# Grouped attention: the product of values and probabilities as three float32r passes, one step later

**Profiler page.** The page is one execution under the profiler, slowest core; times in us unless marked ns, Lnnn a source line. Parts: engine busy times, 40 slices in busy tenths (PEclk is TensorE's granted clock), DMA queues, the critical chain, the costliest instruction groups (busy, mean ns, idle before and its releaser), DMA issues. The chain is left out here.

```text
span 1396.9 us, 16940 instructions
## 1 busy us (share of the span) xinstructions
PE 1260.3 (90%) x5528; PEld 883.3 (63%) x5528; DVE 927.6 (66%) x1623; ACT 425.8 (30%) x1107; POOL 503.8 (36%) x451
## 2 busy tenths in 40 slices
PE   5995789889999999999999999759999799788986
PEld 4852486467777777777777777546788455344443
DVE  5249775477677767777767777645555588565885
ACT  4132302113323233232332323336231344203443
POOL 3212554454443434444344342103111024443550
PEclk9998998999999999999999999979999999987998
DMA  5000013010100101010100100032000300000001
GB/s 220 0 0 0 1 36 139 23 46 31 33 29 31 30 30 31 29 38 23 38 30 23 38 23 1 0 147 97 0 0 1 124 1 1 0 0 0 1 1 60
DMA packets 21207, 47.36 MB, mean 34 GB/s; under 512 B 3937, under 2 KB 4706, under 8 KB 19618
## 3 DMA queue, kind: packets, MB, share of 16 engines
q1 hardware_dynamic: 21154, 46.69, 9.8%
HBM read 44.59 MB, written 2.10 MB: 33 GB/s over the span
## 5 line engine op out<-in xcount | busy, mean ns | idle before, releaser
L779 POOL TENSOR_TENSOR a_qT<-a_turned 128x512 f32<-128x512 f32 x64 | 81.5, 1273 | 271.2 <-DVE a_turned L998 271.2
L937 ACT ACTIVATE a_prob<-ps,a_bias 128x128 f32<-128x128 f32 x256 | 90.4, 365 | 174.8 <-DVE a_bias L1027 174.8
L39 PE MATMUL ps<-a_wo,a_oT 128*128 (+1 forms) x256 | 112.6, 440 | 10.7 <-DVE a_oT L51 10.7
L1020 DVE COPY_PREDICATED ps<-a_hidden,a_fill 128x512 f32<-128x512 int32 x64 | 71.7, 1120 | 66.1 <-issue 65.5
L39 PE MATMUL ps<-a_xT,a_wq 128*128 128x512 f32 x256 | 112.1, 438 | 0.2 <-DVE a_xT L51 0.2
L41 PE MATMUL ps<-a_wo,a_oT 128*128 (+1 forms) x256 | 102.3, 400 | 0.0
L41 PE MATMUL ps<-a_xT,a_wq 128*128 128x512 f32 x256 | 101.7, 397 | 0.0
L40 PE MATMUL ps<-a_xT,a_wq 128*128 128x512 f32 x256 | 101.7, 397 | 0.0
L40 PE MATMUL ps<-a_wo,a_oT 128*128 (+1 forms) x256 | 101.3, 396 | 0.0
L879 PEld LDWEIGHTS ps<-a_kT,a_qT 128*128 128x128 f32 x512 | 66.5, 193 | 41.4 <-issue 38.7
L121 POOL TENSOR_SCALAR varpe<-meanvar 128x1 f32<-128x1 f32 x64 | 28.8, 450 | 163.9 <-DVE meanvar L116 163.9
(11 more groups left out here) (308 smaller groups left out, 3069.6 us busy)
## 6 DMA issues: line engine op xcount, KB each, us to landing
a_piece<-in_a_wq SPq DMA_DIRECT2D x32, 256.0 KB, 2.6
a_piece<-in_a_wo SPq DMA_DIRECT2D x32, 256.0 KB, 3.0
f_whole<-in_f_w SPq DMA_DIRECT2D x6, 1024.0 KB, 5.4
ctxT<-in_ctxT SPq DMA_DIRECT2D x2, 1024.0 KB, 7.8
x<-in_x SPq DMA_DIRECT2D x8, 256.0 KB, 11.4
f_w<-in_f_w SPq DMA_DIRECT2D x2, 1024.0 KB, 7.5
a_wk<-in_a_wk SPq DMA_DIRECT2D x8, 256.0 KB, 2.7
a_wv<-in_a_wv SPq DMA_DIRECT2D x1, 2048.0 KB, 12.9
```

The costliest lines, as they stand in the source:

```text
L39: nc.tensor.matmul(out, weights[HI], moving[HI], start=first, stop=False)
L779: nc.gpsimd.tensor_tensor(dst, turned[:, slot, 0, :], turned[:, slot, 1, :], ALU.add)\
L937: nc.scalar.activation(prob[:, slot, h, :], ps[:, S_BANK, h * P:(h + 1) * P], ACT.Exp, bias=bias[:, slot, h:h + 1], scale=scale, accum_out ...
L1020: nc.vector.copy_predicated(scores, hidden[:, b, :].unsqueeze(1).to_broadcast([P, R, P]), fill[:, :].unsqueeze(1).to_broadcast([P, R, P])) ...
```

**Timings so far.**

| | before |
|---|---|
| median time (3 runs, 1399.3 to 1403.81) | 1403.54 us |
| span of the profiled execution | 1396.9 us |
| TensorE busy over the span | 1260.3 us (90%) |
| VectorE, ScalarE, GpSimd busy | 927.6, 425.8, 503.8 us |
| granted TensorE clock, mean of the span | 0.960 |
| window 340 to 840 us, inside the attention loop: TensorE busy in each 100 us | 99.22 to 99.54 us |
| the same, granted clock | 1.00 |
| the same, VectorE busy in each 100 us | 70.76 to 72.34 us |
| window 840 to 940 us, with the end of the loop: TensorE busy, clock | 77.21 us, 0.89 |

**Task.**

```python
def _L1_xattn_ref(query, key, value, position_ids, src_mask, Wq, Wk, Wv, Wo):
    ...
    q = (query @ Wq).reshape(nb, q_len, H, D).transpose(0, 2, 1, 3)
    k = (key @ Wk).reshape(nb, q_len, KVH, D).transpose(0, 2, 1, 3)
    v = (value @ Wv).reshape(nb, q_len, KVH, D).transpose(0, 2, 1, 3)
    ...
    q = q * cos + _rotate_half(q) * sin
    k = k * cos + _rotate_half(k) * sin
    k = jnp.repeat(k, GROUPS, axis=1)
    v = jnp.repeat(v, GROUPS, axis=1)
    scores = jnp.einsum('bhqd,bhkd->bhqk', q, k) / jnp.sqrt(jnp.float32(D))
    mask = src_mask[:, None]
    scores = jnp.where(mask == 0, jnp.float32(-1000000000.0), scores)
    attn = jax.nn.softmax(scores, axis=-1)
    x = jnp.einsum('bhqk,bhkd->bhqd', attn, v)
    x = x.transpose(0, 2, 1, 3).reshape(nb, q_len, H * D)
    return x @ Wo
```

**Change tried.** The values and the transposed probabilities are each kept as a high and a low float32r part. ScalarE still copies them out of PSUM, which now gives the high part, and VectorE subtracts it from PSUM for the low part. The product of step t-1 becomes three single passes and is issued on TensorE behind the scores of step t; ScalarE copies its result behind the exponentials and the copy of values of step t. The mask is turned in place, which frees the room of one tile, and ten names of loads share semaphores of earlier loads.

```diff
--- before.py
+++ after.py
@@ -22,6 +22,11 @@
 HI, LO = 0, 1
+SHARED = {"f1_gw": "x0", "f1_small": "x1", "f1_b2": "x2", "f2_bias": "x3", "a2_table": "ctxT0", "a2_ahead": "ctxT1",
+          "a2_ctx": "a0_w1", "f2_w": "a0_w0", "a3_consts": "a0_v", "f3_consts": "a0_w2"}
 def after_first(eng, sem, value):
@@ -100,6 +105,7 @@
     def load(self, eng, name, dst, src):
+        name = SHARED.get(name, name)
         if name not in self.loaded:
             self.loaded[name] = [self.sem(f"{name}_loaded"), 0]
         sem, _ = self.loaded[name]
@@ -108,7 +114,7 @@
     def arrived(self, eng, name):
-        eng.wait_ge(*self.loaded[name])
+        eng.wait_ge(*self.loaded[SHARED.get(name, name)])
     def row_stats(self, dve, link, b):
@@ -694,7 +700,7 @@
     wk_loaded, piece_loaded = a["wk_loaded"], a["piece_loaded"]
     QK_BANK, V_BANK, S_BANK, PT_BANK, OT_BANK, Y_BANK = 0, 2, 3, 4, 5, 6
     with ExitStack() as ctx:
-        hidden = k.sb(ctx, "a1_hidden", [P, NB, P], I32)
+        hidden = mask
         fill = k.sb(ctx, "a1_fill", [P, P])
         gate = k.sb(ctx, "a1_gate", [P, 1])
         wq = k.sb(ctx, "a1_wq", [P, 2, R, C, HD], F32R)
@@ -702,21 +708,21 @@
         xT = k.sb(ctx, "a1_xT", [P, 2, C, TOK], F32R)
         qT = k.sb(ctx, "a1_qT", [P, R, TOK])
         kT = k.sb(ctx, "a1_kT", [P, TOK])
-        v = k.sb(ctx, "a1_v", [P, NB, HD])
+        v = k.sb(ctx, "a1_v", [P, 2, NB, HD], F32R)
         turned = k.sb(ctx, "a1_turned", [P, 2, 2, HALF])
         negmax = k.sb(ctx, "a1_negmax", [P, 2, R])
         bias = k.sb(ctx, "a1_bias", [P, 2, R])
         total = k.sb(ctx, "a1_total", [P, 2, R])
         inv = k.sb(ctx, "a1_inv", [P, 2, R])
         prob = k.sb(ctx, "a1_prob", [P, 2, R, P])
-        probT = k.sb(ctx, "a1_probT", [P, 2, R * P])
+        probT = k.sb(ctx, "a1_probT", [P, 2, 2, R * P], F32R)
         oT = k.sb(ctx, "a1_oT", [P, 2, 2, R * P], F32R)
         wo = k.sb(ctx, "a1_wo", [P, 2, 2, R, D], F32R)
         S = {n: k.sem("a1_" + n) for n in (
             "qk_ready",
             "turned", "rotated", "v_ready", "v_copied", "s_ready", "bias_ready", "exp_ready", "prob_ready",
             "pt_ready", "pt_copied", "ot_ready", "ot_copied", "y_ready", "y_added",
-            "split", "low_ready")}
+            "split", "low_ready", "v_high", "pt_high")}
         block = ctx.enter_context(nc.Block())
         def rotation(half, h):
@@ -879,6 +885,8 @@
                     last = nc.tensor.matmul(ps[:, S_BANK, h * P:(h + 1) * P], qT[:, h, b * P:(b + 1) * P],
                                             kT[:, b * P:(b + 1) * P], start=True, stop=True)
                 last.then_inc(S["s_ready"], 1)
+                if before(g, b):
+                    attend(*before(g, b))
                 if b < 4:
                     unit(g, 1, b)
                 elif project:
@@ -890,13 +898,16 @@
                 k.transpose4(PT_BANK, prob[:, b % 2, :, :].rearrange("p h k -> p (h k)")).then_inc(S["pt_ready"], 1)
                 if before(g, b):
                     output(*before(g, b), (2, 3))
+            def attend(g, b):
+                t = 8 * g + b
                 pe.wait_ge(S["pt_copied"], t + 1)
                 pe.wait_ge(S["v_copied"], t + 1)
                 if before(g, b):
                     pe.wait_ge(S["low_ready"], NB + t)
-                nc.tensor.matmul(ps[:, OT_BANK, :], v[:, b, :], probT[:, b % 2, :], start=True, stop=True)\
+                split_product(nc, ps[:, OT_BANK, :], parts(v, b), [probT[:, b % 2, part, :] for part in (HI, LO)])\
                   .then_inc(S["ot_ready"], 1)
-
             k.arrived(pe, "a1_wv")
             project(0, 0, [-1])
@@ -919,6 +930,7 @@
             with pe.Fori(1, G - 1) as g:
                 group(g)
             group(G - 1, last=True)
+            attend(G - 1, NB - 1)
             output(G - 1, NB - 1, range(R))
         @block.scalar
@@ -926,7 +938,7 @@
             def copy_v(g, b):
                 act.wait_ge(S["v_ready"], 8 * g + b + 1)
                 after_first(act, S["ot_ready"], 8 * g - 8 + b + 1)
-                nc.scalar.copy(v[:, b, :], ps[:, V_BANK, 0:HD]).then_inc(S["v_copied"], 1)
+                nc.scalar.copy(v[:, HI, b, :], ps[:, V_BANK, 0:HD]).then_inc(S["v_high"], 1)
             def step(g, b, project):
                 t = 8 * g + b
@@ -941,12 +953,16 @@
                     copy_v(g, b + 4)
                 elif project:
                     copy_v(g + 1, b - 4)
+                if before(g, b):
+                    copy_o(*before(g, b))
                 act.wait_ge(S["pt_ready"], t + 1)
-                after_first(act, S["ot_ready"], t - 1)
-                nc.scalar.copy(probT[:, slot, :], ps[:, PT_BANK, :]).then_inc(S["pt_copied"], 1)
+                nc.scalar.copy(probT[:, slot, HI, :], ps[:, PT_BANK, :]).then_inc(S["pt_high"], 1)
+            def copy_o(g, b):
+                t = 8 * g + b
                 act.wait_ge(S["ot_ready"], t + 1)
                 after_first(act, S["y_ready"], t - 1)
-                nc.scalar.copy(oT[:, slot, HI, :], ps[:, OT_BANK, :]).then_inc(S["ot_copied"], 1)
+                nc.scalar.copy(oT[:, b % 2, HI, :], ps[:, OT_BANK, :]).then_inc(S["ot_copied"], 1)
             for b in range(NB):
                 act.wait_ge(k.xt_ready, NB * 2 + b + 1)
@@ -963,6 +979,7 @@
             with act.Fori(1, G - 1) as g:
                 group(g)
             group(G - 1, last=True)
+            copy_o(G - 1, NB - 1)
         @block.vector
         def _(dve):
@@ -997,6 +1014,16 @@
                 nc.vector.tensor_tensor(turned[0:hot, slot, 1, :], bank[hot:P, :], sin[hot:P, tok], ALU.mult)
                 nc.vector.tensor_tensor(turned[hot:P, slot, 1, :], bank[0:hot, :], sin[0:hot, tok], ALU.mult)\
                   .then_inc(S["turned"], 1)
+            def prob_low(g, b):
+                t = 8 * g + b
+                dve.wait_ge(S["pt_high"], t + 1)
+                low_part(nc.vector, probT[:, b % 2, LO, :], ps[:, PT_BANK, :], probT[:, b % 2, HI, :])\
+                  .then_inc(S["pt_copied"], 1)
+            def v_low(g, b):
+                dve.wait_ge(S["v_high"], 8 * g + b + 1)
+                low_part(nc.vector, v[:, LO, b, :], ps[:, V_BANK, 0:HD], v[:, HI, b, :]).then_inc(S["v_copied"], 1)
             def add(g, b, last):
@@ -1039,6 +1066,11 @@
                   .then_inc(S["prob_ready"], 1)
                 if project or b < 4:
                     turn(next_g, half, h)
+                prob_low(g, b)
+                if b < 4:
+                    v_low(g, b + 4)
+                elif project:
+                    v_low(g + 1, b - 4)
                 if before(g, b):
                     add(*before(g, b), last if b else None)
@@ -1049,8 +1081,11 @@
                     x_low(b - 1)
                 if b >= 4:
                     turn(0, 0, b - 5)
+                if b >= 5:
+                    v_low(0, b - 5)
             x_low(NB - 1)
             turn(0, 0, R - 1)
+            v_low(0, R - 1)
             k.arrived(dve, "a1_mask")
             link(nc.vector.memset(fill[:, :], -1e9 / scale))
             link(nc.vector.tensor_scalar(hidden[:, :, :], mask[:, :, :], 0.0, None, ALU.is_equal))
@@ -1784,7 +1819,7 @@
 def project_context(k, pe, a, n, bank):
-    pe.wait_ge(*((a["made_copied"], n) if n else k.loaded["a3_consts"]))
+    pe.wait_ge(*((a["made_copied"], n) if n else k.loaded[SHARED["a3_consts"]]))
     PROJ = a["proj"].shape[2]
     for c in range(C):
         left = k.ctxT[:, c, (n - 1) * P:n * P] if n else a["ones"][:, :]
```

**Predicted.** TensorE was taken to bound the attention loop; a 2.3 us stall minus 0.16 us saved gave 2.1 us in each of some 63 steps, +135 us, so 1538 us, between 1505 and 1580.

**Effect.** Change in run time: +8.6%.

| | before | after |
|---|---|---|
| median time, 5 runs each | 1401.88 us (1399.3 to 1403.81) | 1522.36 us (1518.96 to 1524.22) |
| ratio, 95% interval | | 1.0859 (1.0836 to 1.0882) |
| profiled execution: its time, its span | | 1518.96 us, 1517.0 us |
| span before | 1396.9 us | |
| TensorE busy over the span | 1260.3 us (90%) | 1268.4 us (84%) |

The kernel became 8.6% slower; the forecast was 1538 us in a range of 1505 to 1580.

What follows compares the result with a forecast made beforehand.

Steps and rivals of the forecast that it cites:

- TensorE is the limit, and has to be judged by what its next instruction waits for: Attention loop: TensorE 99% busy from 340 to 840 us and in order, so work and waits both count.
- A stall of 2.3 us: 0.36 to the copy of values, 0.27, 0.58, 0.68, and 0.4 for handovers: Before each output product TensorE stands for value copy, output copy, VectorE's low part and handovers: 2.3 us a step.
- The probabilities, normalised behind that low part, are ready before the transposes want them: On VectorE, normalised probabilities come about a microsecond later, yet before the transposes need them; no size added.
- 0.16 us less in each step for the product: Values-probabilities product on TensorE: three passes about 0.70 us against 0.86, 0.16 less in 64 steps, 10 us in all.
- VectorE has room for the low parts: Attention loop: VectorE gets two more low parts, about 0.9 us a step, and has room for them.
- In the last four steps the stall is about as long: Last four steps: no values are copied, but the output copy stays behind the exponentials, so the stall is about as long.
- The forecast's high end: Upper end of the range, 1580 us: a lower granted clock once TensorE idles a fifth of each step.

**Why the prediction was right, and where its sizes were off.**

The forecast was 1538 us, slower than before; measured were 1522.36 us against 1401.88, +120.5. The mechanism was right; two terms were off in opposite directions, and the total came out closer than they did.

**The main cause.** ScalarE copies the attention output of a step only behind the next step's exponentials and behind the copy of its values, and TensorE, which runs in order, stands before the output product until this copy and VectorE's low part behind it are done. It stands so in 63 of 64 steps, 115.1 us in all by the profile, against 10.7 us before. With the copy moved ahead of the exponentials, and nothing else changed, the kernel takes 1394.36 us (ratio to before 0.9978, 0.9962 to 0.9994) and this wait is 10.0 us. With the copy between the exponentials and the copy of values it takes 1458.72 us (one run) and the wait is 56.5 us.

**"TensorE is the limit, and has to be judged by what its next instruction waits for": right.** TensorE was 99% busy in the loop before and 84% after, with a granted clock of 1.00 before and 0.98 to 1.00 after in each 100 us between 400 and 900 us. Over the span its busy time grew by 8.1 us and its idle time by 112.0: the loss is waiting, not work.

**"A stall of 2.3 us: 0.36 to the copy of values, 0.27, 0.58, 0.68, and 0.4 for handovers": right in mechanism, too large in size.** The eight matmuls of the values take 0.81 us until the next can start (527.66 to 528.47 before), so in the step of the changed kernel at 592 us the output product could have begun at 593.06; it began at 595.17, 2.11 us later. The two copies of ScalarE follow each other after 0.16 us, not after the 0.27 us that the first one's row shows, and the handovers, for which the forecast had only an estimate, came to 0.31 (0.03 from ScalarE's copy to VectorE, 0.28 from VectorE to TensorE). The next such stall was 1.81 us. Over the loop the stall added about 120 us (worked out below), 1.9 us in each of 63 steps: some 25 us less than 2.3 a step would be. Part of that was made up by a wait of the scores that the forecast had at nothing. Another 1.7 us of the distance to 1538 is the start: the loss was added to 1403.54, the median of three runs, and that of five is 1401.88.

**"The probabilities, normalised behind that low part, are ready before the transposes want them": right.** In the same step they are done at 595.70 us and the transposes start at 596.66.

**"0.16 us less in each step for the product": right as a length, and worth almost nothing.** The three passes take 0.70 us of their own against 0.86. The Trainium skill, "FP8 and Floating Point Precision", TensorE Precision Notes, has true FP32 as four passes through the array. The trace comes near it: 0.86 us against 0.23 us for a single pass is 3.7. With the early copy, three passes gave 0.9978 of the time before and the float32 product in the same new place 0.9982; the intervals overlap.

**"VectorE has room for the low parts": right.** VectorE's busy time rose by 53.9 us over the span. With the float32 product and no added low parts, but product and copy in the new places, the kernel took 1536.42 us: the loss does not come from them. They are not free in every place: with the three passes and the low parts, but product and copy at their old places, the kernel took 1441.69 us (ratio 1.0298), as the product then waits for the low part of the probabilities, 30.7 us in 43 steps.

**"In the last four steps the stall is about as long": right for what the change adds.** The output product already waited 2.31 or 2.32 us there before, which the forecast did not say; after the change it waits 3.77 to 4.43, on average 1.9 us more. The rows show one thing more: around such a wait the granted clock falls for some microseconds towards the lower of its two levels. Window view, four stretches of 11 to 12 us at the end of the loop after (window: length, busy us and count of each engine, granted clock, DMA share, GB/s):

```profile
990.00:1001.00 11.00, 7.23 (x24) 5.51 (x23) 3.89 (x9) 2.57 (x10) 1.59 (x4) 0.69 0.00 0
1001.00:1012.00 11.00, 6.57 (x29) 5.15 (x28) 5.21 (x11) 2.57 (x10) 1.15 (x2) 0.84 0.00 0
1012.00:1023.00 11.00, 6.58 (x29) 5.13 (x28) 5.17 (x11) 2.57 (x10) 1.17 (x2) 0.84 0.01 1
1023.00:1035.00 12.00, 7.57 (x28) 5.92 (x27) 5.25 (x12) 2.57 (x10) 1.15 (x2) 0.72 0.00 1
```

After the wait that ends at 994.76 us the passes follow each other 0.43 us apart (995.77 and 996.20) and not 0.23: the level of 1.2 GHz. The kernel before had such stretches too, at 0.81 and 0.79 in two of four; after its other two waits of 2.3 us (up to 885.12 and 902.27) the passes kept 0.23. The forecast's high end assumed this for the whole loop; the ordinary steps, with about 2 us of idle time in 10, kept 0.98 to 1.00.

**What the forecast left out: the wait of the scores.** With the product gone from the end of the step, the scores follow the output product at once, and once in four steps they arrive before GpSimd has added the rotated queries: 11.2 us of waits after against 2.8 before.

**The account of the loop.** Output product's wait, 115.1 + 1.6 - 10.7 = 106.0 us. The profile counts a wait from the modelled end of the last matmul, 0.25 us after the next one could start (593.31 against 593.06 in the step at 592 us); for 58 newly waiting steps that is another 14 us, 120 in all. Scores 8.4 us. Product -10 us (64 times 0.16). Sum 118 us of 119.9; the slower clock of the last steps lies in what is left and was not priced.

**What else the early copy gives.** With the copy ahead of the exponentials the kernel gains 4 us in its loop (598.9 against 603.1 us), although the shorter product and the longer wait of the scores cancel, -10 and +10.4 us. The starts of the scores show about 3 us of it. An ordinary step takes 8.66 us before and 8.50 with the early copy, but before, nine of the 64 steps, each the one behind a key projection, took 8.94 to 9.12. In that from 545.10 to 554.19 us (9.09) VectorE's masked copy took 1.70 us and made what stands behind it late, the low part of the attention output first (timeline of the kernel before):

```profile
546.20 1.70 DVE L1020 COPY_PREDICATED ps<-a_hidden,a_fill 128x512 f32<-128x512 int32 x1 [1.07 <-issue]
...
548.83 0.68 DVE L51 TENSOR_TENSOR a_oT<-ps,a_oT 128x512 fp32r<-128x512 f32 x1
...
549.79 0.50 PE L39 MATMUL ps<-a_wo,a_oT 128*128 x1
```

Against a step of 8.66 the output product starts 0.20 us later and the transposes another 0.18. With the early copy the steps in this place take 8.50, all but the first of them. What the first and last few steps add was not followed.

**What to carry to other kernels.**

When a product is moved to a later place, move every step of its way to the consumer with it: an engine that runs in order makes the copy wait for all that stands ahead of it, here a copy that itself waits for the very unit of work that was meant to cover the delay. Before judging a saved 0.16 us, write down for each instruction of the chain what stands ahead of it on its own engine, and take a step of each kind (here with and without a key projection, and the last steps), as they stall differently. A piece of work at the end of a step may also be cover for something that no row of it names: take it away, and the next wait (here the rotation on GpSimd) comes into view.

**What the runs showed of the hardware.**

VectorE's masked copy (two operands in SBUF) took 1.12 us on average before, 1.23 after and 1.52 in the loop with the three passes in the old place, for the same 128x512. Its length goes with what GpSimd does when it starts. Three pairs of rows from the timelines, the first of the kernel after, the second of the kernel with the copy ahead of the exponentials, the third of the kernel with the three passes in the old place:

```profile
599.03 1.04 POOL L791 TENSOR_TENSOR a_wq<-a_piece,a_one 128x512 fp32r<-128x512 f32 x1
...
599.59 1.03 DVE L1047 COPY_PREDICATED ps<-a_mask,a_fill 128x512 f32<-128x512 int32 x1
```
```profile
560.86 1.04 POOL L791 TENSOR_TENSOR a_wq<-a_piece,a_one 128x512 fp32r<-128x512 f32 x1
...
561.12 1.33 DVE L1047 COPY_PREDICATED ps<-a_mask,a_fill 128x512 f32<-128x512 int32 x1
```
```profile
563.99 1.28 POOL L56 TENSOR_TENSOR a_wq<-a_piece,a_wq 128x512 fp32r<-128x512 f32 x1
...
564.30 1.52 DVE L1043 COPY_PREDICATED ps<-a_mask,a_fill 128x512 f32<-128x512 int32 x1 [1.24 <-issue]
```

In these three pairs the masked copy starts inside a GpSimd operation and ends 0.55 us after it: 600.62 against 600.07, 562.45 against 561.90, 565.82 against 565.27. It is so throughout: in the loops of these three kernels and of the kernel before, all 211 masked copies that start at least 0.1 us before the end of a 512-column GpSimd operation end 0.54 to 0.57 us after it. One that started with GpSimd idle took 0.70 us (958.38 in the kernel after). In the kernel before one took 0.69 us at 525.08, when GpSimd's operation had 0.04 us to go, and there GpSimd's low part, which started at 525.30, was the longer one, 1.62 us instead of 1.28. The Trainium skill, "SBUF — State Buffer", SBUF: two separate sides, has a pair of ports shared by the two engines as an exclusive lock: a VectorE operation with two inputs in SBUF and a GpSimd operation that reads SBUF do not run together, and the one that comes second blocks. The trace agrees: either engine is the longer one when it comes second. This blocking has no part in the main loss, since there the copy of the attention output began behind the copy of values (593.42), later than the end of the exponentials (592.71); in the kernel with the copy between exponentials and values it lies ahead of that copy, but what it costs there was not measured.

ScalarE's rows can overlap: a copy of 0.27 us is followed by the next after 0.16 us (593.42 and 593.58), and an exponential of 0.37 us by its sum after 0.27 (591.20 and 591.47). So a chain on one engine is summed by starts and not by lengths.
